# Attention steps two by two on TensorE, with six probability buffers

### What does this kernel compute?

```python
q = _rmsnorm((x @ Wq).reshape(B, T, H, D), q_rms_w)
k = _rmsnorm((x @ Wk).reshape(B, T, H, D), k_rms_w)
v = (x @ Wv).reshape(B, T, H, D)
gate = softplus(einsum('bthd,hd->bht', k, u_n) / sqrt(D))
bias = -dist[None, None] * omega_eff[None, :, None, None] * gate[:, :, None, :]
bias = where(causal[None, None], bias, -inf)
scores = einsum('bihd,bjhd->bhij', q, k) * scale + bias
attn = softmax(scores, axis=-1)
y = einsum('bhij,bjhd->bihd', attn, v).reshape(B, T, H * D)
return y @ Wproj
```

### Which lines change?

TensorE now makes the scores of two steps, then the fill of two steps, then the values of two steps; ScalarE's exponentials run two steps ahead. There are six probability buffers instead of four, and the tables and the staging area in SBUF are moved or cut to make room. The projection and the first half's denominators move to steps 4 to 6, V to steps 7 and 8, QK by up to one step; the row work of VectorE and the squares move one step on, and the low part of the rows moves from the end of a turn to step 1 of the next.

```diff
-NPROBS = 4
+NPROBS = 6
...
-        stage = at_sb("stage", [P, 3, HID])
+        stage = at_sb("stage", [P, 2, HID])
...
-        FILL = {0: [(QK, 0), (QK, 1)], 1: [(DEN, 1), (QK, 2)], 2: [(QK, 3)], 3: [(PR, 0)], 4: [(PR, 1), (DEN, 0)],
-                5: [], 6: [(V, 0)], 7: [(V, 1)], 8: [], 9: [], 10: [], 11: []}
+        FILL = {0: [(QK, 0), (QK, 1)], 1: [(DEN, 1)], 2: [(QK, 2)], 3: [(QK, 3)], 4: [(PR, 0)], 5: [(PR, 1)], 6: [(DEN, 0)],
+                7: [(V, 0)], 8: [(V, 1)], 9: [], 10: [], 11: []}
...
             scores(0, 0, 0)
+            scores(0, 0, 1)
...
-                    for s in range(NS):
-                        if s + 1 < NS:
-
-                            pe.wait_ge(at_exp.sem, at_exp.at(n, s))
-                            scores(n, u, s + 1)
-                        else:
-
-                            pe.wait_ge(at_op[1 - u].sem, at_op[1 - u].at(m + u, 80))
-                            pe.wait_ge(at_exp.sem, at_exp.at(n, s))
-                            scores(n + 1, 1 - u, 0)
+                    def fill(s):
                         for kind, i in FILL[s]:
...
+                    for s in range(0, NS, 2):
+                        if s + 2 == NS:
+                            pe.wait_ge(at_op[1 - u].sem, at_op[1 - u].at(m + u, 80))
+                        for k in range(2):
+                            pe.wait_ge(at_exp.sem, at_exp.at(n, s + k + 1))
+                            if s + 2 < NS:
+                                scores(n, u, s + k + 2)
+                            else:
+                                scores(n + 1, 1 - u, k)
+                        fill(s)
+                        fill(s + 1)
                         values(s)
+                        values(s + 1)
...
+            exp_step(0, 0)
+            exp_step(0, 1)
...
+                        if s + 2 < NS:
+                            exp_step(n, s + 2)
+                        else:
+                            exp_step(n + 1, s + 2 - NS)
                         for kind, i in FILL[s]:
...
-                        if s == 3:
+                        if s == 4:
                             squares(turn, n + 2, (ORDER[QK, 2], ORDER[QK, 3]))
-                        if s == 10:
+                        if s == 11:
                             rows_hi(n + 2, (at_op[1 - u].sem, at_op[1 - u].at(m + u, 80)))
...
+                        if s == 1:
+                            rows_lo(n + 1)
...
-                        if s == 3:
+                        if s == 4:
                             rows_reduce(a, st)
-                        if s == 5:
+                        if s == 6:
                             rows_root(a, st)
-                        if s == 6:
+                        if s == 7:
                             rows_norm(a, st)
-                        if s == 7:
+                        if s == 8:
                             rows_gain(a, st)
                             rows_gate(a, st, b_next, p_next)
-                        if s == 11:
-                            rows_lo(a)
```

More of the change, by code:

```diff
@@ L84, in constants @@
     c["ident"] = np.eye(P, dtype=f)
-    c["ident16"] = np.eye(P, dtype=np.float16)
     dm = np.eye(P, dtype=f) - np.eye(P, k=1, dtype=f)
@@ L192, in mixed_stack @@
         ident = sb("ident_s", [P, P])
-        g2 = sb("g2", [P, C])
         gam = sb("gam", [P, C])
@@ L215, in mixed_stack @@
         uw = fr_sb("uw", [P, NH, D])
+        gnt = fr_sb("gnt", [P, NG])
+        fb1 = fr_sb("fb1", [P, NJ])
+        g2 = fr_sb("g2", [P, C])
         front_memory.close()
@@ L226, in mixed_stack @@
         xt_lo = at_sb("xt_lo", [P, B * S], F16)
-        stage = at_sb("stage", [P, 3, HID])
+        stage = at_sb("stage", [P, 2, HID])
         wqkv = [at_sb(f"wqkv_{h}", [P, NPAIR * 384], F16) for h in "hl"]
         wp = at_sb("wp", [P, NPAIR * C])
-        ident16 = at_sb("ident16_s", [P, P], F16)
         dmat, dfirst, dprev, bmat, bfirst, bprev = (tables[:, n, :] for n in range(6))
         mask16 = at_sb("mask16_s", [P, 4, P], F16)
-        gnt = at_sb("gnt", [P, NG])
-        fb1 = at_sb("fb1", [P, NJ])
         fb2 = at_sb("fb2", [P, C])
@@ L318, in mixed_stack @@
         s_const = sem("const_loaded")
-        s_piece = [sem(f"piece{n}_loaded") for n in range(3)]
+        s_piece = [sem(f"piece{n}_loaded") for n in range(2)]
         s_split = sem("piece_split")
@@ L342, in staged @@
         def staged(n, shape):
-            s = stage[:, n % 3, 0:int(np.prod(shape[1:]))]
+            s = stage[:, n % 2, 0:int(np.prod(shape[1:]))]
             return s.rearrange("p (j c) -> p j c", j=shape[1]) if len(shape) == 3 else s
@@ L351, in mixed_stack @@
             (g2[0:NG, :], guid), (g2[NG:P, :], guid), (fb1[:, :], f_b1),
-            (fb2[:, :], f_b2.partition_broadcast(P)), (ident16[:, :], k["ident16"]), (mask16[:, :, :], k["mask16"].rearrange("p (n c) -> p n c", n=4)),
+            (fb2[:, :], f_b2.partition_broadcast(P)), (mask16[:, :, :], k["mask16"].rearrange("p (n c) -> p n c", n=4)),
             (slopes[:, :], k["slopes"]), (keypos[:, :], k["keypos"]), (om[:, :], omega.partition_broadcast(P)),
@@ L494, in mixed_stack @@
         at_av = count("at_av_done", NS, first=NPROBS)
-        at_sum = count("at_probs_summed", SUMS[-1], first=4)
+        at_sum = count("at_probs_summed", SUMS[-1], first=7)
         at_rden = count("at_rden_step", 4)
@@ L734, in attention_act, with exp_step @@
                     take_v(n, 0, a, i)
+            def exp_step(n, s):
+                c, kt = STEPS[s]
+                w = HALF - max(0, kt * P - c * HALF)
+                act.wait_ge(at_scores.sem, at_scores.at(n, s + 1))
+                act.wait_ge(at_av.sem, at_av.at(n, s + 1 - NPROBS))
+                before = s - NPROBS
+                act.wait_ge(at_sum.sem, at_sum.at(n, SUMS[before] - (SUMS[-1] if before < 0 else 0)))
+                act.activation(probs[s % NPROBS][:, :, 0:w],
+                               sc[s % 2][:, :].rearrange("p (e q) -> p e q", e=2)[:, :, 0:w],
+                               ACT.Exp).then_inc(at_exp.sem, 1)
             act.sem_inc(at_exp.sem, 2)
+            exp_step(0, 0)
+            exp_step(0, 1)
             with act.Fori(0, NP // 2) as m:
@@ L915, in attention_dve @@
                         bs.end()
-                    rows_lo(a)
+                    if a == 0:
+                        rows_lo(a)
                     st.end()
@@ L919, in attention_dve @@
             dve.sem_inc(at_norm.sem, 1)
-            dve.sem_inc(at_sum.sem, 4)
+            dve.sem_inc(at_sum.sem, 7)
             with dve.Fori(0, NP // 2) as m:
@@ L1621, in _ @@
             for n, (src, shape, _) in enumerate(pieces):
-                if n >= 3:
-                    sp.wait_ge(s_split, SPLITS * (n - 2))
-                sp.dma_start(staged(n, shape), src).then_inc(s_piece[n % 3], 16)
+                if n >= 2:
+                    sp.wait_ge(s_split, SPLITS * (n - 1))
+                sp.dma_start(staged(n, shape), src).then_inc(s_piece[n % 2], 16)
             sp.wait_ge(s_init, N_INIT)
@@ L1644, in _ @@
                 w = staged(n, shape)
-                pool.wait_ge(s_piece[n % 3], 16 * (n // 3 + 1))
+                pool.wait_ge(s_piece[n % 2], 16 * (n // 2 + 1))
                 pool.tensor_scalar(w, w, WS, None, ALU.mult).then_inc(s_split, 1)
```

### Where does the old version spend its time?

How to read it: one execution, slowest core, us unless ns; L and a number is a source line. 1 busy time by engine, 2 the same in 40 slices (tenths; PEclk the granted TensorE clock), 3 DMA queues, 4 the chain that set the end, 5 groups by cost and what they waited for, 6 DMA issues and landing times.

```text
span 1629.7 us, 36183 instructions
## 1 busy us (share of the span) xinstructions
PE 1299.3 (80%) x11615; PEld 688.1 (42%) x11615; DVE 1242.1 (76%) x3074; ACT 890.6 (55%) x1478; POOL 230.6 (14%) x250
## 2 busy tenths in 40 slices
PE   3365554379999999999999999999999339889880
PEld 2243332334343443434434343343434237777760
DVE  4778776578888888888888888888888776345555
ACT  3045233456666666666666666666666336546651
POOL 4400000000000000000000000000000054634403
PEclk9587786689999999999999999999999669999995
DMA  6400000123121121211212112121221134532111
GB/s 182 163 1 1 1 1 1 27 35 61 27 56 37 29 57 33 52 34 38 55 27 60 33 34 52 33 53 33 43 50 27 26 88 94 120 95 60 58 40 52
DMA packets 213659, 80.06 MB, mean 49 GB/s; under 512 B 181810, under 2 KB 208452, under 8 KB 212948
## 3 DMA queue, kind: packets, MB, share of 16 engines
q1 hardware_dynamic: 197332, 64.69, 18.3%
q0 software_dynamic: 4096, 8.40, 1.7%
q10 hardware_dynamic: 12160, 6.03, 1.2%
HBM read 16.92 MB, written 18.35 MB: 22 GB/s over the span
## 4 chain that ended last, share of the span: by engine, by line
PE 62%; DVE 15%; ACT 12%; issue 8%; POOL 1%; DMA 1%; ACTq 0%; SPq 0%; POOLq 0%; DVEq 0%
PE sc L601 14%; PE av L632 14%; PE wk L568 4%; PE wk L608 4%; ACT probs L750 3%; PE sc L1127 3%; ACT psums L715 2%; PE av L1146 2%; PE wk L539 2%; PE av L1144 2%; PE sc L1130 2%; PE wk L541 1%; PE wk L540 1%; DVE psums L860 1%; ACT psums L717 1%
## 5 line engine op out<-in xcount | busy, mean ns | idle before, releaser
L632 PE MATMUL av<-probs,v_rows 128*64 128x512 f32 (+3 forms) x1536 | 330.8, 509 | 26.0 <-ACT probs L750 26.0
L750 ACT ACTIVATE probs<-sc 128x1024 f32<-128x1024 f32 (+3 forms) x384 | 305.8, 805 | 47.2 <-PE sc L601 42.1
L601 PE MATMUL sc<-opq,opk 64*128 64x512 f16 (+3 forms) x2310 | 255.9, 327 | 12.0 <-ACT v_rows L686 11.2
L880 DVE TENSOR_TENSOR psums<-psums,probs 128x1024 f32<-128x1024 f32 (+3 forms) x256 | 219.2, 856 | 12.1 <-DVE rst L430 6.7
L601 PEld LDWEIGHTS sc<-opq,opk 64*128 64x128 f16 x2310 | 79.0, 94 | 271.2 <-issue 160.6
L1430 DVE TENSOR_TENSOR mo_hidden_lo<-mo_hidden,mo_hidden_hi 128x512 f16<-128x512 f32 x92 | 63.5, 690 | 113.7 <-ACT mo_hidden_hi L1236 113.5
L632 PEld LDWEIGHTS av<-probs,v_rows 128*64 128x64 f32 x1536 | 78.8, 135 | 123.4 <-issue 62.8
L601 PE MATMUL sc<-ramp_s,opb 64*128 64x512 f16 (+3 forms) x770 | 126.1, 324 | 0.0
L680 ACT ACTIVATE raw<-wk 128x512 f32<-128x512 f32 x136 | 80.6, 593 | 51.3 <-PE wk L541 49.3
L1008 POOL COPY wps<-wp 128x128 f32 x32 | 9.3, 292 | 688.1 <-PE wk L568 427.5
L715 ACT ACTIVATE psums<-wk 128x512 f32<-128x512 f32 x65 | 38.8, 598 | 123.6 <-PE wk L608 123.6
(11 more groups left out here) (307 smaller groups left out, 3185.8 us busy)
## 6 DMA issues: line engine op xcount, KB each, us to landing
sorted_rows<-y SPq DMA_DIRECT2D x4, 1472.0 KB, 9.7
expert_rows<-mo_out_rows ACTq DMA_DIRECT2D x20, 256.0 KB, 2.3
stage<-in_L_ffn_W SPq DMA_DIRECT2D x18, 256.0 KB, 2.9
x<-in_L_attn_embeddings SPq DMA_DIRECT2D x4, 512.0 KB, 6.9
out<-x SPq DMA_DIRECT2D x3, 512.0 KB, 3.3
ramp_s<-const_ramp SPq DMA_DIRECT2D x1, 1152.0 KB, 5.9
opq<-rows SPq DMA_TRANSPOSE x66, 3.2
opk<-rows SPq DMA_TRANSPOSE x66, 3.2
```

Of the source, the lines that this page charges most:

```text
L601: last = pe.matmul(sc[s % 2][:, e * 512:e * 512 + cols], left[half, :], right[half, :], start=n_part == 0, stop=n_part == len(passes) - 1, ...
L632: last = pe.matmul(av[c][e * D:(e + 1) * D, off:HALF], v_rows[u][:, kt, e * D:(e + 1) * D], probs[s % NPROBS][:, e, 0:HALF - off], start=k ...
L750: act.activation(probs[s % NPROBS][:, :, 0:w], sc[s % 2][:, :].rearrange("p (e q) -> p e q", e=2)[:, :, 0:w], ACT.Exp).then_inc(at_exp.sem, 1)
L880: dve.tensor_tensor(total[:, :, off:HALF], base[:, :, off:HALF], p[:, :, 0:HALF - off], ALU.add).then_inc(at_sum.sem, 1)
```

### How fast was the old version?

| what | before |
|---|---|
| median of 3 runs (lowest to highest) | 1632.0 us (1630.25 to 1634.88) |
| the profiled execution: its time, its span | 1631.72 us, 1629.7 us |
| TensorE matmul busy, share of the span | 1299.3 us, 80% |
| VectorE busy | 1242.1 us, 76% |
| ScalarE busy | 890.6 us, 55% |
| GpSimd busy | 230.6 us, 14% |
| chain that ended last, by engine | PE 62%, DVE 15%, ACT 12%, issue 8% |

### What did the forecast say?

It took a ring of waits round each turn as the bound: 29.2 us, 0.5 more than before, so 32 x 0.5 is 16 us slower, less a little for overlap. It predicted 1643 us, range 1600 to 1672.

### What happened to the run time?

The edit cost 5.4% of the run time.

| what | after | before, measured beside it |
|---|---|---|
| median of 4 runs (lowest to highest) | 1722.45 us (1720.76 to 1724.35) | 1632.81 us (1630.25 to 1634.88) |
| ratio of the times, 95% interval | 1.0545 (1.0525 to 1.0566) | |
| span of the profiled execution | 1719.9 us | 1629.7 us |

A forecast was written before the change was run, and what follows sets the result against it.

The forecast's parts named there:

- Fewer switches save TensorE time: Attention loop: some 19 instead of 33 switches a turn, about 0.1 us each, save 1.4 to 2 us of TensorE.
- the saving turns into a wait ahead of the denominators: Attention loop: TensorE's saved time becomes waiting before the denominators, which need ScalarE's copy of the first q/k bank.
- The length of the ring: Waits running once round each turn, from gain through denominators back to gain: 29.2 us, 0.5 more than before.
- 6.4 us for five groups of matmuls: TensorE after the denominators: values 0-1, scores 4-5, projections, values 2-3 and scores 6 take 6.4 us.
- The rest of the sum: Other parts, such as ScalarE's high part 2.0 us, reduction 2.3, additions and projection sum 3.0, within 29.2 us.
- 3.1 us from exponential 6 to the reduction: ScalarE's exponential 6 (1.0) and the squares behind it (1.9), with hand-overs 3.1 us.
- 28.7 us: Attention loop before the change: a turn takes about 28.7 us, from 308 ScalarE instructions at 26 a turn.
- the 16 us forecast: Whole attention loop: 32 turns, each 0.5 us longer, add 16 us, less a little for overlapping VectorE instructions.
- The other side, 1574 us: If the first bank's copy comes early enough, 14 switches saved at about 0.13 us are worth 58 us; faster 0.27.

### Why was the prediction right in its direction and wrong in its size?

**Main cause.** The change moves the squares and VectorE's row work (reduction, root, normalization, gain) one step later. They stand in a ring of waits that closes every turn: the gain releases ScalarE's high part of the rows, behind it come exponential 2 and the copy of the first q/k bank, and that bank is needed by TensorE's late denominators (those of the second half of the queries, made in step 1 of the next turn). TensorE idled 3.3 us on average ahead of them; behind the idle time its granted clock fell to 0.50, and the matmuls there, which stand in the ring too, took longer. With the row work put back one step and everything else of the change kept, the kernel took 1597.1 us instead of 1722.5 us, 125 us less and 2.1% below the kernel before.

**Fewer switches save TensorE time: as forecast, and a little more.** The prediction took about 0.1 us for a switch between kinds of matmul and 1.4 to 2 us of TensorE saved a turn. TensorE was busy 328.51 of 340 us at 28.97 us a turn, so 28.0 us a turn. With the row work put back it is 317.62 of 340 us at 27.77 us a turn, 25.9 us. That is 2.1 us less; no run tells how much of it comes from the switches.

**That the saving turns into a wait ahead of the denominators: right.** TensorE idled there 3.64 us in one traced turn, released by ScalarE's copy of the bank, and ScalarE had waited 2.29 us for the gain.

**The length of the ring, added up to 29.2 us a turn: the step that failed.** The prediction added up the instructions once round the ring. It priced the denominators at 1.0 us, and values 0 and 1 (inside 6.4 us for five groups of matmuls) also as they run at the upper clock. It did so although the sum itself said that TensorE would wait ahead of them every turn. In the turn of the changed kernel that is shown they took 1.76 and 2.29 us, at a granted clock of 0.50 right after the wait; at the upper clock they take 0.91 and 1.61 us. Since TensorE stands in the ring, this made the whole turn longer. With 27 extra matmuls a turn in the wait (filler, whose results nothing reads), which kept the clock at 1.00, the kernel took 1663.4 us. So the clock cost 59 us of the 90, two thirds, and no term of the prediction was for it.

The Trainium skill, TensorE: Matmul & The Clock Gate, section HAM oscillation — how this bites in real kernels, describes this pattern for a loop that waits for data: the clock is lowered in each wait, so that every pass starts slow and the cost is paid as often as the loop turns. This trace agrees, with waits on another engine's copy in the place of a DMA: a granted clock of 0.93 over the stage, against 1.00 with the filler.

**The rest of the sum: somewhat short.** At the upper clock, with the filler, the ring was 29.76 us a turn by measurement, 0.56 us more than the 29.2 us. One term that was missing is seen in the traced turn: the first half's normalization waited 0.66 us for ScalarE's reciprocal. The prediction took VectorE's own additions as the last to end there. Another was short: from the start of values 0 and 1 to exponential 6 it was 6.82 us with the filler, not 6.4; smaller errors the other way (2.85 instead of 3.1 us from exponential 6 to the reduction) made up for a part. The turn before was 28.97 us, not 28.7 us. The ring thus accounts for about 0.8 us a turn, 25 us, near the 16 us forecast, partly by luck, as the turn before and the ring after were both reckoned short.

**The other side, 1574 us.** The prediction gave this time for the case that TensorE is not held at the denominators. With the row work put back TensorE was held 1.5 us a turn on average instead of 3.3 us, and the time was 1597.1 us. The way existed; this change did not take it.

**What the runs do not tell.** The six buffers and the low part in the next turn were not run alone, and neither was the later row work without the pairs, so it is not known whether it would cost the kernel before as much. The run with the row work put back moved five things at once (squares, reduction, root, normalization, and gain with gate) and does not divide its gain among them; moving only VectorE's addition of step 8 behind the gain gave 41 us (1681.2 us). When ScalarE's high part alone was moved behind the late denominators, the kernel took 1662.6 us and TensorE waited for VectorE's last additions of probabilities instead, 37.8 us in 17 waits: the row work had two links to the denominators.

### What carries over to other kernels?

When a bounding engine is given less work, follow the waits of one loop pass round until they close on themselves, and add up that ring: it, not the busy share, is the floor of the new pass. An instruction that stands ahead of a hand-over in the ring can cost its duration in every pass: a 1.22 us addition moved behind the gain gave 1.3 us a turn here, of which the clock may have a part. Where the sum says that TensorE will now wait at a fixed place each pass, price the matmuls behind the wait at the lower clock as well. Filler matmuls in the wait, here 27 a turn, separate the cost of the clock from that of the wait in one run.

### What was not expected of the hardware?

The lower clock behind the wait cost more than all the rest of the loss, 59 of 90 us. In the turn shown TensorE idled 3.64 us, the granted clock read 0.50 from 719 to 722 us, and keeping TensorE busy with 27 useless matmuls a turn made the kernel 59 us faster. With only ScalarE's high part moved behind the late denominators, where the waits were 2.2 us on average, the clock still read 0.95 over the stage from 560 to 900 us; with the row work put back, where they were 1.5 us, it read 1.00.
